# A state-space scan inside a four-block network: states summed by transposes that add up in PSUM

## The diff under test

The sum over the states now comes out with tokens on the partitions. For each state and each tile of 128 tokens, the product of state and C is the stationary operand of a transpose with the identity, and the transposes add up in `ssm_ps`. The product with diag(D) is made in the same layout, in four pieces, with the input as the stationary operand. VectorE adds the finished half from PSUM directly to the residual (`ssm_add`), in place of ScalarE's copy (`move_sum`), the transposes and the additions after them (`ssm_out`). The waits on the copy become waits on that addition. The list of stages has a new order throughout; two parts of each list are shown.

```diff
...
-            ffn_down.0.3 ffn_h.0.8 ffn_h.0.9 ffn_down.0.4 ffn_out.0 ffn_in.1 ffn.1.0 ssm_norm.0 ffn.1.1 ffn_h.1.0
-            ffn.1.2 ssm_in.0 ssm_proj.0 ffn_h.1.1 ssm_exp.0 ssm_delta.0 ffn.1.3 ffn_down.1.0 ssm.0.0 ffn_h.1.2
-            ssm_a.0.0 ffn.1.4 ffn_h.1.3 ffn.1.5 ffn_down.1.1 ssm.0.1 ssm_a.0.1 ssm_sum.0.0 ffn_h.1.4 ssm_a.0.2
-            ssm_a.0.3 ssm_a.0.4 ssm.0.2 ffn.1.6 ffn_h.1.5 ssm_sum.0.1 ffn.1.7 ffn_down.1.2 ssm_a.0.5 ssm_sum.0.2
-            ssm.0.3 ssm.0.4 ssm.0.5 ssm_a.0.6 ffn_h.1.6 move_sum.0.0 ffn.1.8 ffn_h.1.7 ssm_a.0.7 ffn_load.2 ffn.1.9
-            ssm_sum.0.3 ssm_sum.0.4 ffn_down.1.3 ssm_sum.0.5 ffn_h.1.8 ffn_h.1.9 ssm.0.6 ffn_down.1.4 ssm.0.7
-            ffn_out.1 ffn_in.2 ssm_sum.0.6 ssm_sum.0.7 ffn_load.3 move_sum.0.1 ssm_out.0 ffn.2.0 ssm_norm.1 ffn.2.1
-            ffn_h.2.0 ffn.2.2 ssm_in.1 ssm_proj.1 gates_in.0 gates.0 ssm_exp.1 places.0 ffn_h.2.1 ssm_delta.1
-            ssm_a.1.0 rounds.0.0 ffn.2.3 ssm.1.0 ffn_down.2.0 ffn_h.2.2 ffn.2.4 ffn_h.2.3 ssm_a.1.1 ffn.2.5 ssm_a.1.2
...
-            shared.2.1 ssm_sum.3.1 ssm_a.3.5 ssm_a.3.6 shared_mm.2.2 ssm_sum.3.2 ssm_sum.3.3 ssm_sum.3.4 ssm.3.5
-            shared.2.2 move_sum.3.0 ssm_sum.3.5 ssm_sum.3.6 ssm_a.3.7 ssm.3.6 ssm_sum.3.7 ssm.3.7 rounds.2.1
-            rounds.2.2 shared_out.2.0 move_sum.3.1 ssm_out.3 awake.3.16 gates_in.3 gates.3 awake.3.17 awake.3.18
-            awake.3.19 awake.3.20 awake.3.21 awake.3.22 awake.3.23 places.3 gates_turn.3 rounds.3.0 rounds.3.1
-            shared_out.2.1 rounds.3.2 shared_mm.3.0 shared_mm.3.1 tables.3 awake.3.32 awake.3.33 shared.3.0
-            shared.3.1 shared_mm.3.2 awake.3.34 awake.3.35 shared.3.2"""
...
+            ffn_h.0.9 ffn_down.0.4 ffn_in.1.0 ffn.1.0 ffn_out.0.0 ssm_norm.0.0 ffn.1.1 ffn_h.1.0 ffn.1.2 ssm_in.0.0
+            ssm_proj.0.0 ffn_h.1.1 ssm_exp.0.0 ssm_delta.0.0 ffn.1.3 ffn_load.2.0 ffn_down.1.0 ffn_h.1.2 ffn.1.4 ssm.0.0
+            ssm_a.0.0 ffn_h.1.3 ffn.1.5 ssm_a.0.1 ffn_down.1.1 ffn_h.1.4 ssm.0.1 ffn.1.6 ssm_a.0.2 ssm.0.2 ssm_sum.0.0
+            ffn_h.1.5 ffn.1.7 ffn_down.1.2 ssm_a.0.3 ssm.0.3 ssm_a.0.4 ffn_h.1.6 ssm.0.4 ffn.1.8 ssm_sum.0.1 ffn_h.1.7
+            ssm_sum.0.2 ssm_sum.0.3 ssm_a.0.5 ffn.1.9 ffn_down.1.3 ssm_add.0.0 ffn_h.1.8 ffn_h.1.9 ssm_a.0.6 ssm.0.5 ssm.0.6
+            ssm_sum.0.4 ssm_a.0.7 ffn_down.1.4 ffn_in.2.0 ssm.0.7 ffn.2.0 ffn_out.1.0 ssm_sum.0.5 ssm_sum.0.6 ssm_norm.1.0
+            ffn.2.1 ssm_add.0.1 ssm_sum.0.7 ffn_h.2.0 ffn.2.2 ssm_in.1.0 ssm_proj.1.0 ssm_exp.1.0 gates_in.0.0 ssm_delta.1.0
+            ffn_h.2.1 gates.0.0 ssm.1.0 ffn.2.3 ssm.1.1 ssm.1.2 ssm_a.1.0 ffn_down.2.0 ssm_a.1.1 ssm_a.1.2 ffn_h.2.2
+            ssm_sum.1.0 ffn_h.2.3 ffn.2.4 ffn.2.5 ffn_down.2.1 ssm_a.1.3 ssm_sum.1.1 ssm_a.1.4 ssm_sum.1.2 places.0.0
...
+            shared.1.2 ssm.3.4 ssm_sum.3.2 shared_out.1.0 rounds.2.0 ssm.3.5 ssm_a.3.4 ssm_sum.3.3 ssm_add.3.0 ssm_a.3.5
+            shared_out.1.1 ssm_a.3.6 ssm_sum.3.4 ssm_sum.3.5 ssm.3.6 ssm.3.7 rounds.2.1 ssm_sum.3.6 ssm_a.3.7
+            weights_more.3.0 shared_mm.2.0 shared_mm.2.1 shared.2.0 ssm_sum.3.7 ssm_add.3.1 gates_in.3.0 rounds.2.2
+            shared_mm.2.2 awake.3.16 awake.3.17 shared.2.1 shared.2.2 awake.3.18 awake.3.19 gates.3.0 awake.3.20
+            shared_out.2.0 awake.3.21 awake.3.22 gates_turn.3.0 places.3.0 awake.3.23 rounds.3.0 awake.3.32 rounds.3.1
+            awake.3.33 rounds.3.2 shared_out.2.1 shared.3.0 shared_mm.3.0 shared_mm.3.1 awake.3.34 tables.3.0 shared.3.1
+            shared_mm.3.2 awake.3.35 shared.3.2"""
...
-        TURNS = dict(attn_turn=2, attn_qkv=1, ffn_in=(3, 3, 2, 2), ffn_h=1, ssm_in=2, ssm_out=2, gates_in=2, gates_turn=2, places=1, tables=1)
+        TURNS = dict(attn_turn=2, attn_qkv=1, ffn_in=(3, 3, 2, 2), ffn_h=1, ssm_in=2, gates_in=2, gates_turn=2, places=1, tables=1)
...
                 elif p < RING - 1:
                     sp.wait_ge(hc_ready, B * GROUPS)
                 elif p < RING:
-                    sp.wait_ge(x_after_ssm, B * (J // 2))
+                    sp.wait_ge(x_after_ssm, B * K)
                     sp.wait_ge(gate_steps, B * GT)
                     sp.wait_ge(turn_moved, turn_uses_to("gates_turn", B - 1, 0))
                     sp.wait_ge(table_stored, 16 * B)
...
                         n, b = normed
                         pe.wait_ge(ln_steps[n], (b + 1) * LN - J + j0 + 2)
                     if after_ssm is not None:
-                        pe.wait_ge(x_after_ssm, after_ssm * (J // 2) + j0 // 2 + 1)
+                        pe.wait_ge(x_after_ssm, (after_ssm + 1) * K)
                     transposes([((jj * K + k) * P, P, P, src[:, j0 + jj, k * P:(k + 1) * P])
                                 for jj in range(min(2, tiles - j0)) for k in range(K)])
                 pe.wait_ge(turn_moved, turn.so_far())
...
                 if b == 0:
                     pe.wait_ge(pool_consts, 13)
                 else:
-                    pe.wait_ge(y_moved, B * K)
+                    pe.wait_ge(x_after_ssm, B * K)
                 for _ in range(2):
                     pe.matmul(ssm_ps[:, 0:D], ident[:], zeros[:, 0:D], start=True, stop=True)
 
...
                 c = g // PER_CHUNK
                 if b == 0 and g == 0:
                     pe.wait_ge(diag_ready, K)
+                tokens = [slice(j * P, (j + 1) * P) for j in range(J)]
                 if g % PER_CHUNK == 0:
-                    wait_from_one(pe, y_moved, b * K + c)
-                    pe.matmul(ssm_ps[:], d_diag[:, c, :], y_fm[:, c, :], start=True, stop=False)
+                    wait_from_one(pe, x_after_ssm, b * K + c)
+                    for j in range(J):
+                        pe.matmul(ssm_ps[:, tokens[j]], y_fm[:, c, tokens[j]], d_diag[:, c, :],
+                                  start=(j == 0), stop=False, skip_group_check=True)
                 pe.wait_ge(hc_ready, b * GROUPS + g + 1)
                 for n in range(GROUP):
-                    mm = pe.matmul(ssm_ps[:], ident[:], hs[:, g % HS_RING, n, :], start=False,
-                                   stop=(g % PER_CHUNK == PER_CHUNK - 1 and n == GROUP - 1))
+                    last = g % PER_CHUNK == PER_CHUNK - 1 and n == GROUP - 1
+                    for j in range(J):
+                        mm = pe.matmul(ssm_ps[:, tokens[j]], hs[:, g % HS_RING, n, tokens[j]], ident[:],
+                                       is_transpose=True, start=False, stop=last, skip_group_check=True)
                 mm.then_inc(group_summed, 1)
-
-            def ssm_out(b, _):
-                pe.wait_ge(y_moved, (b + 1) * K)
-                for j0 in range(0, J, 2):
-                    transposes([((jj * K + c) * P, P, P, y_fm[:, c, (j0 + jj) * P:(j0 + jj + 1) * P])
-                                for jj in range(2) for c in range(K)])
 
             def gates_in(b, _):
                 pe.wait_ge(w_tail_loaded, 16 * 5)
...
                     nc.scalar.activation(d_a[:, g % 2, n, 1:L], delta[:, c, 1:L], ACT.Exp,
                                          scale=a_col[:, c, n0 + n:n0 + n + 1]).then_inc(da_ready, 1)
 
-            def move_sum(b, c):
-                act.wait_ge(group_summed, b * GROUPS + (c + 1) * PER_CHUNK)
-                nc.scalar.copy(y_fm[:, c, :], ssm_ps[:]).then_inc(y_moved, 1)
-
             def gates_in(b, _):
                 move_tiles(back_t if b == B - 1 else gate_t[b], J)
 
...
                 dve.wait_ge(scanned, at + 1)
                 tt(buf, buf, bc[:, NS + n0:NS + n0 + GROUP, :], ALU.mult).then_inc(hc_ready, 1)
 
-            def ssm_out(b, _):
-                for j0 in range(0, J, 2):
-                    slot, use = turn.next()
-                    dve.wait_ge(turn_filled, use + 1)
-                    xb = x_res[:, bass.ds(b * J + j0, 2), :]
-                    tt(xb, xb, turn_ps[slot][:].rearrange("p (j d) -> p j d", j=2), ALU.add).then_inc(x_after_ssm, 1)
-                wait_apart(dve, passed["dve"], (x_after_ssm, (b + 1) * (J // 2)))
-                dve.sem_inc(turn_moved, J // 2)
+            def ssm_add(b, c):
+                dve.wait_ge(group_summed, b * GROUPS + (c + 1) * PER_CHUNK)
+                xb = x_res[:, b * J:(b + 1) * J, c * P:(c + 1) * P]
+                tt(xb, xb, ssm_ps[:].rearrange("p (j d) -> p j d", j=J), ALU.add).then_inc(x_after_ssm, 1)
+                if c == K - 1:
+                    dve.wait_ge(x_after_ssm, (b + 1) * K)
 
             def gates_in(b, _):
                 wait_apart(dve, passed["dve"], (table_stored, b * 16))
...
-                [(turn, TURNS, ("ssm_out", "tables")),
+                [(turn, TURNS, ("tables",)),
                  (misc, MISCS, ("route_slots", "gates", "shared_out"))])
```

More of the change, by code:

```diff
@@ L344, in build @@
         group_summed = sem("group_summed")
-        y_moved = sem("y_moved")
         x_after_ssm = sem("x_after_ssm")
@@ L402, in build @@
-            ffn_out.1 ffn_in.2 ssm_sum.0.6 ssm_sum.0.7 ffn_load.3 move_sum.0.1 ssm_out.0 ffn.2.0 ssm_norm.1 ffn.2.1
```

(47 more changed lines are left out.)

## What the kernel has to compute

```
x_dbl = einsum('bld,kd->blk', x, W_xproj)            # x is layernorm(residual)
dt_r, B_ssm, C_ssm = split(x_dbl)                    # 32, 8 and 8 columns
delta = softplus(einsum('blr,dr->bld', dt_r, W_dt) + b_dt)
A = -exp(A_log)                                      # 256 features x 8 states
dA = exp(delta[..., None] * A)
dBu = (delta * x)[..., None] * B_ssm[:, :, None, :]
h = associative_scan(dA, dBu, axis=1)                # h_t = dA_t * h_(t-1) + dBu_t
y = einsum('bldn,bln->bld', h, C_ssm) + x * D_param
residual = residual + y
```

## The kernel as it stood

| what | value |
|---|---|
| time, median of 3 runs | 686.12 us (685.46 to 688.4) |
| the profiled execution, first to last instruction (span) | 687.0 us |
| TensorE matmul busy | 580.7 us (85% of the span) |
| VectorE busy | 513.6 us (75%) |
| ScalarE busy | 194.3 us (28%) |
| GpSimd busy | 126.6 us (18%) |
| mean granted TensorE clock | 0.925 |
| chain that ended last | TensorE 35%, VectorE 34%, DMA 16%, issue 6%, ScalarE 4% |
| addition of y to the residual (VectorE, 128x512) | 680 ns each, 8 of them |

### Its profile

How to read it: one execution, slowest core, us unless ns; L and a number is a source line. 1 busy time by engine, 2 the same in 40 slices (tenths; PEclk the granted TensorE clock), 3 DMA queues, 4 the chain that set the end, 5 groups by cost and what they waited for, 6 DMA issues and landing times.

```text
span 687.0 us, 7110 instructions
## 1 busy us (share of the span) xinstructions
PE 580.7 (85%) x2169; PEld 328.1 (48%) x2169; DVE 513.6 (75%) x1182; ACT 194.3 (28%) x380; POOL 126.6 (18%) x121
## 2 busy tenths in 40 slices
PE   7569999689998869987899947969689899989954
PEld 6445565435555346553356423544255444434543
DVE  6989888066896849999689998589998465456535
ACT  1112221126432244331553212522201223222100
POOL 2121120300002000030000030000000466678600
PEclk9889999899999959999799986889889999999979
DMA  7941000309101191010550011994056299996488
GB/s 278 408 162 47 16 31 1 123 17 356 42 0 58 45 339 67 1 62 0 217 191 24 1 39 63 368 379 165 0 198 220 76 310 347 355 344 119 60 282 344
DMA packets 62740, 105.72 MB, mean 154 GB/s; under 512 B 6097, under 2 KB 51921, under 8 KB 62193
## 3 DMA queue, kind: packets, MB, share of 16 engines
q1 hardware_dynamic: 51792, 85.97, 35.4%
q0 software_dynamic: 8608, 17.21, 9.9%
q10 hardware_dynamic: 2304, 2.10, 0.9%
HBM read 79.80 MB, written 25.46 MB: 153 GB/s over the span
## 4 chain that ended last, share of the span: by engine, by line
PE 35%; DVE 34%; DMA 16%; issue 6%; ACT 4%; POOL 3%; SPq 1%; DVEq 0%; POOLq 0%; ACTq 0%
DMA part_rows<-bc,att_s 11%; PE gate_ps L740 7%; DVE scan_area L1370 7%; PE up_ps L740 6%; PE misc_ps L757 5%; PE turn_ps L678 4%; DVE scan_area L1366 3%; DVE scan_area L1373 3%; DMA bc<-part_rows 3%; PE ssm_ps L789 2%; PE misc_ps L851 2%; PE misc_ps L776 2%; DVE work L1462 2%; DVE sig L1310 1%; DVE keep L1460 1%
## 5 line engine op out<-in xcount | busy, mean ns | idle before, releaser
L1370 DVE TENSOR_TENSOR_SCAN scan_area<-scan_area 128x1024 f32<-128x1024 f32 x32 | 73.3, 2292 | 4.7 <-DVE scan_area L1366 0.9
L740 PE MATMUL gate_ps<-big,front_area 128*128 x144 | 74.9, 646 | 1.4 <-ACT front_area L940 1.4
L789 PE MATMUL ssm_ps<-scan_area,ident 128*128 128x512 f32 x128 | 63.3, 627 | 12.2 <-DVE scan_area L1373 11.4
L740 PE MATMUL up_ps<-big,front_area 128*128 x144 | 69.8, 607 | 0.0
L757 PE MATMUL misc_ps<-big,front_area 128*128 x288 | 65.6, 381 | 4.2 <-ACT front_area L940 3.8
L757 PEld LDWEIGHTS misc_ps<-big,front_area 128*128 128x128 f32 x288 | 54.3, 190 | 18.4 <-issue 11.8
L976 ACT ACTIVATE sig<-gate_ps 128x512 f32<-128x512 f32 (+1 forms) x48 | 28.6, 596 | 106.9 <-PE up_ps L740 65.6
L663 POOL DMA_INDIRECT part_rows<-bc,att_s x32 | 50.5, 1577 | 21.9 <-DMA part_rows<-bc,att_s 14.0
L1040 ACT ACTIVATE scan_area<-scan_area,a_col 128x511 f32<-128x511 f32 x64 | 42.2, 713 | 40.3 <-DVE scan_area L1370 36.3
L634 POOL DMA_INDIRECT front_area<-ysorted_dram,slot_idx x16 | 18.8, 1176 | 185.5 <-DMA ysorted_dram<-front_area 181.8
L699 PE MATMUL ssm_ps<-zeros,ident 128*128 128x256 f32 x112 | 32.7, 450 | 16.9 <-ACT front_area L940 13.0
(11 more groups left out here) (275 smaller groups left out, 937.8 us busy)
## 6 DMA issues: line engine op xcount, KB each, us to landing
bc<-bc_dram SPq DMA_DIRECT2D x4, 4096.0 KB, 13.6
big<-in_wgu SPq DMA_DIRECT2D x14, 704.0 KB
part_rows<-zeros SPq DMA_DIRECT2D x16, 512.0 KB, 15.3
front_area<-in_wgu SPq DMA_DIRECT2D x6, 704.0 KB
scan_area<-in_wgu SPq DMA_DIRECT2D x6, 704.0 KB
big<-part_rows SPq DMA_DIRECT2D x8, 512.0 KB, 6.4
big<-in_wd SPq DMA_DIRECT2D x12, 256.0 KB
table<-row_area SPq DMA_DIRECT2D x4, 640.0 KB, 7.9
```

The costliest lines, as they stand in the source:

```text
L740: mm = pe.matmul(bank[:], xs_t[:, k, j, :], gu0[:, expert_of[b, j], k, g, half * 512:(half + 1) * 512], start=(k == 0), stop=(k == K - 1))
L789: mm = pe.matmul(ssm_ps[:], ident[:], hs[:, g % HS_RING, n, :], start=False, stop=(g % PER_CHUNK == PER_CHUNK - 1 and n == GROUP - 1))
L1370: nc.vector.tensor_tensor_scan(buf.rearrange(flat), d_a[:, g % 2, :, :].rearrange(flat), buf.rearrange(flat), 0.0, ALU.mult, ALU.add).then ...
```

## Forecast, written ahead of the run

TensorE was taken to bound batch 0's scans and VectorE batch 3's. Path savings of about 8 us, 2 to 3 us and about 1 us made near 12 us, giving 674 us, between 664 and 684.

## On the chip

Run time went down by 3.6%.

| | before | after |
|---|---|---|
| time, median of 4 runs each | 687.26 us | 663.19 us (660.74 to 666.61) |
| ratio, 95% interval | 1 | 0.9642 (0.9615 to 0.9669) |
| profiled execution, span | 687.0 us | 662.9 us (its own time 664.68 us) |
| TensorE matmul busy | 580.7 us | 555.4 us |
| VectorE busy | 513.6 us | 512.9 us |

What follows compares the result with a forecast made beforehand.

Steps and rivals of the forecast that it cites:

- A group of sums falls from 1.72 to some 0.87 us: Sums of two states: eight adding transposes replace four matmul instructions, if they run like moving ones; 1.72 us becomes some 0.87.
- the 27 for the sums and the 4 for the transposes after them: TensorE time freed: about 27 us over 32 groups of sums, plus 1.09 us per batch from 8 transposes removed.
- the few tenths allowed: Product with D in four pieces: may cost TensorE a few tenths of a us more per half.
- About 8 us in batch 0, 2 to 3 in batches 1 and 2, 1 at the end, near 12 in all: Savings on the path: nearly all groups in batch 0, alternating engines in batches 1 and 2, little in batch 3.
- The new order gets no term: List of stages: the new order can move the time by several us either way, and nothing was added for it.
- The copy's replacement by a VectorE addition is a wash: PSUM bank release: a VectorE addition of about 0.68 us replaces ScalarE's copy of 0.59 us, with no net effect.
- VectorE holds the path in batch 3's scans: From 440 to 520 us VectorE bounds, busy 75 of 80 us, so faster sums save only about 1 us.
- The way to end slower, TensorE waiting for additions behind scans: At each half, with slow transposes or clock falls: eight waits and falls of about 1.7 us, near 689 us; slower 0.12.

## Afterwards

### Why the prediction had the sign and half the size

The main cause of the 24.6 us is a shortening of the gaps between one batch's scans and the next one's, by 28.5 us in sum (145.5 to 117.0 us). All of it comes only with cheap sums (transposes that add up), the direct addition and the new order together: with the new order left out the gaps sum to 137.9 us, with the direct addition left out to 138.9, with the cheap sums left out to 126.9. The runs, as ratios to the kernel before:

| the sum and its way to the residual | old order | new order |
|---|---|---|
| matmuls, copy by ScalarE | 1 | 1.019 |
| transposes that add up, copy by ScalarE | 1.002 | 0.998 |
| plain matmuls in pieces, added directly | not run | 0.987 |
| transposes that add up, added directly | 0.996 (1.024 with the additions at the copies' places) | 0.964 |

The order and the direct addition depend on each other most. The order brings 0.4% while ScalarE's copy stays (0.998 against 1.002), and 3.1% with the direct addition; the direct addition brings 0.6% in the old order and 3.4% in the new one. Cheap sums bring 2.1 to 2.3% in the new order, with the copy as with the direct addition. So the sign came out right in good part by luck: in the old order the change gains 0.45% at most, and the new order, which the forecast left open in sign, brought the rest.

Point by point:

- **A group of sums falls from 1.72 to some 0.87 us: right.** After the change eight transposes that add up take 0.87 us, as those that only move. TensorE's busy time fell by 25 us, somewhat less than the 27 for the sums and the 4 for the transposes after them. The product with D in four pieces takes 0.91 us against 0.86, less than the few tenths allowed.
- **About 8 us in batch 0, 2 to 3 in batches 1 and 2, 1 at the end, near 12 in all: this step failed.** It took every TensorE instruction on the chain for one whose saving shortens the chain. With the cheap sums alone in the old order, ScalarE's copy kept, the kernel took 689.49 us, ratio 1.0017 (0.9994 to 1.0040). From 170 to 213 us VectorE was already busy 40.2 of 43 us before, so behind TensorE's chain stood a second one almost as long: batch 0's scans, from first to last, took 44.4 us before and 43.8 in that run. TensorE's waits for scan products rose from 11.4 to 23.0 us instead. With the direct addition as well, placed early, the old order gained 0.45%, some 3 of the 12 us. The stretch from 170 to 213 us, before and then with the cheap sums alone (VectorE is the third figure after the stretch's length):

```profile
170.00:213.00 43.00, 41.50 (x139) 23.88 (x138) 40.16 (x34) 16.46 (x29) 0.00 (x0) 1.00 0.13 45
```

```profile
170.00:213.00 43.00, 40.43 (x191) 28.07 (x189) 40.56 (x35) 17.66 (x31) 0.00 (x0) 1.00 0.18 64
```

- **The new order gets no term: this step failed too, and it is where most of the gain lay.** With the whole change in the old order, its additions placed early, the kernel took 684.67 us, ratio 0.9955; with the new order 0.9642. The order is thus worth 3.1%, some 22 us, to this sum. By itself it costs time: with the old sum it made the kernel 1.9% slower. In the trace it moves work out of the first gap, such as the turning (transposing) of the expert choices, which began 12.6 us ahead of batch 1's first scan and now comes 19 us behind it, and it starts the projection 12.9 us after batch 0's last scan instead of 22.3. What shortens the second and third gaps, by 4.5 and 8.6 us, was not taken apart; in the third such a turning even stands inside the gap now. The scan stretches take that work in and still last 180.4 us against 182.1, since TensorE has the room there: with plain matmuls for the pieces (1.79 us a group) they last 185.4 us, the gaps 126.9, and the time is 680.97 us.
- **The copy's replacement by a VectorE addition is a wash: wrong both ways, by its place.** At the copies' old places in the list the additions made TensorE wait 32.4 us and the kernel 2.4% slower; moved ahead in VectorE's queue they gave that back. In the new order, the step from a copy to the direct addition was worth 3.4%, 23 us. With the copy, the result goes into the buffer of the normed input, and the next batch's input must wait for it; without, it need not. TensorE's waits for that come to 6.6 us in the trace with the copy. How much of the 23 us is that buffer, and how much the copies' and final additions' other places in the list, was not separated.
- **VectorE holds the path in batch 3's scans: right.** From 470 to 500 us it was busy 29.1 of 30 us before, and 29.0 with the cheap sums in the old order, while TensorE's busy time fell from 23.9 to 17.4 us.
- **The way to end slower, TensorE waiting for additions behind scans: a real loss, but not of this kernel.** It made the run with the additions at the copies' places slow; the changed kernel holds 6.7 us of such waits, in two. The other conditions of that way did not hold: the adding transposes ran at 0.87 us a group, and the mean granted clock went from 0.925 to 0.920 only. Its sum was off by a little: eight times 1.7 us on top of 674 make 688 us, and it said 689.

On queues the opening table of the Trainium skill's "TensorE: Matmul & The Clock Gate" says that VectorE takes its work strictly first in, first out; the run with the additions at the copies' places, where TensorE waited 32.4 us for additions queued behind other work, agrees.

What the runs leave open is which of the many moved stages carry the 22 us of the order; none was moved by itself.

### What to carry to other kernels

Where two engines are both busy over 90% of a stretch, as TensorE and VectorE here from 170 to 213 us (41.5 and 40.2 of 43 us), time freed on one can be worth nothing until work is moved into the room it leaves: 25 us of TensorE time gave nothing in the old order, and 15 us in the new one. Look for that work in the serial gaps between such stretches, and price the order of the stages as a term of its own. When the release of a buffer passes to another engine, its place in that engine's queue is part of the change: the same addition cost 19 us more behind the scans than among them.

### What the runs showed of the hardware

- Transposes of 128x128 f32 that add up in PSUM run as fast as those that write: eight in 0.87 us at granted clock 1.00. The same pieces as plain f32 matmuls take 1.79 us, a factor of 2.06; the trace shows each of those as two instructions (512 over the kernel, 275 ns each in the median) and each transpose as one (256, 273 ns). The Trainium skill's "TensorE: Matmul & The Clock Gate", in its section on terms, names a transpose mode that is four times faster for FP32; for whole groups, weight loads included, the measurement gives half of that.
- Less work on TensorE lowered its granted clock, and its work took hardly longer for it. With the sums halved in the old order and the copy kept, the granted clock of the stretch from 380 to 410 us fell from 0.97 to 0.77, after more idle time of the engine, and the mean over the run from 0.925 to 0.905. The gate and up products took 145.7 us in all instead of 144.7. TensorE's whole busy time was 556.1 us there, and 555.4 in the changed kernel, with as many TensorE instructions at a mean granted clock of 0.920.
